# The last batch of a quantised-FFN plus attention kernel: the attention scale folded into the output weight, its product split over four PSUM banks and by head groups

### Which function is being tuned?

```python
x = L0(x, cond)                       # rms norm, gated FFN with 8-bit rows, residual
a_alpha = t @ attn_alpha_w.T          # one row of 256 for each batch
h = gamma * rmsnorm(x) + beta
x = x + a_alpha * (attention(h) @ W_o.T)
f_alpha = t @ ffn_alpha_w.T
h = f_gamma * rmsnorm(x) + f_beta
return x + f_alpha * ((silu(h @ gate_w.T) * (h @ hidden_w.T)) @ out_w.T + out_b)
```

### What was edited?

It touches the last batch alone. POOL multiplies both parts of `wo` by `aalpha`, adds them, and, after ACT's rounding copy, makes the new low part; this is done in four steps, each behind one of the first four `product_pool` of the last batch, with ACT's step behind its fourth `product_act`. The product with `wo` gets four banks, one for each token tile. Its half for head pair 0 is issued ahead of the last values; of the half for pair 1, eight matmuls follow the second kept output piece and need only the high part, and four need the low part; the third kept piece comes behind them. DVE makes pair 1's low part, and adds each tile's bank to `x1_in` in one step. `rstd_pool` goes ahead of `out_pool`. Of the two low parts behind the transposes DVE makes one and POOL the other. The first slice's products are issued with all eight matmuls on the high part first. The unread matmuls go from 10 and 12 to 7 and 5.

```diff
@@ scaled weight, in the last batch @@
+        def scaled_wo_pool(pool, step):
+            halves_of = [x_in[:, 2 * n:2 * n + 2, :, :].rearrange("p t k n -> p t (k n)") for n in range(2)]
+            scale = aalpha[:].unsqueeze(1).broadcast_to([P, GP, D])
+            if step < 2:
+                pool.wait_ge(aalpha_loaded, B * 16)
+                nc.gpsimd.tensor_tensor(halves_of[step], wo[step][:].bitcast(f32), scale, ALU.mult) \
+                    .then_inc(alpha_product, 1)
+            elif step == 2:
+                pool.wait_ge(alpha_product, 2)
+                nc.gpsimd.tensor_tensor(halves_of[0], halves_of[0], halves_of[1], ALU.add).then_inc(alpha_product, 1)
+            else:
+                pool.wait_ge(scaled_high, 1)
+                nc.gpsimd.tensor_tensor(wo[1][:], halves_of[0], wo[0][:].bitcast(f32), ALU.subtract) \
+                    .then_inc(scaled_low, 1)
+        def scaled_wo_act(act):
+            act.wait_ge(alpha_product, 3)
+            nc.scalar.activation(wo[0][:], x_in[:, 0:2, :, :].rearrange("p t k n -> p t (k n)"), ACT.Copy) \
+                .then_inc(scaled_high, 1)
@@ act_batch, behind product_act @@
+                        if not following and p[1] == 3:
+                            scaled_wo_act(act)
@@ pool_batch, behind product_pool @@
+                        if not following and p[1] < 4:
+                            scaled_wo_pool(pool, p[1])
@@ act_after @@
-                squares_act(act, B - 1, m, x1_in)
+                squares_act(act, B - 1, m, x1_in, (o_tok, o_pair)[m])
@@ pool_after @@
-            normalise_pool(pool, B - 1, GP - 1)
+            rstd_pool(pool, B - 1)
             out_pool(pool, B - 2, 1, LAST_OUT)
-            rstd_pool(pool, B - 1)
-            xf_pool(pool, B - 1, (END + 1, END + 1), (0, 1))
+            xf_pool(pool, B - 1, (END, END), (1,))
             bias_pool(pool, B - 1, x1_in)
@@ new @@
+        LAST_WO_BANKS = (psum[6], psum[7], psum[3], psum[1])
+        def last_wo_pe(pe, gp, part):
+            for t in range(T):
+                a, wp = part
+                last = nc.tensor.matmul(LAST_WO_BANKS[t][:, 0:D], split[:, 4 * a + gp, t * P:(t + 1) * P], wo[wp][:, gp, :],
+                                        start=(gp == 0 and part == PARTS[0]), stop=(gp == GP - 1 and part == PARTS[-1]))
+                if gp == GP - 1 and part == PARTS[-1]:
+                    last.then_inc(last_wo_full, 1)
+        def last_x2_dve(dve, t):
+            if t == 0:
+                dve.wait_ge(x1_loaded, B * 16)
+            dve.wait_ge(last_wo_full, t + 1)
+            last = nc.vector.tensor_tensor(x1_in[:, t, :], x1_in[:, t, :], LAST_WO_BANKS[t][:, 0:D], ALU.add)
+            if t % HALF == HALF - 1:
+                last.then_inc(x2_done[t // HALF], 1)
+        def first_hidden_pe(pe, c, use):
+            pe.wait_ge(f_in_high, KD * (c + 1))
+            for n in range(2):
+                pe.wait_ge(pair_free[n], credited(pair_free[n], use))
+            for parts in (PARTS[:2], PARTS[2:]):
+                if parts == PARTS[2:]:
+                    pe.wait_ge(f_in_low, credited(f_in_low, KD * (c + 1)))
+                for n, weight in enumerate((gate_w, hidden_w)):
+                    for i, (a, wp, k) in enumerate([(a, wp, k) for a, wp in parts for k in range(KD)]):
+                        last = nc.tensor.matmul(work_bank(n, 0, True)[:], weight[wp][:, k, 0:P], xf_part[a][:, k, :],
...
+                    if parts == PARTS[2:]:
+                        last.then_inc(pair_full[n], 1)
@@ pe_after @@
+            pe.wait_ge(raw_read, credited(raw_read, B * RAWS * G))
+            pe.wait_ge(pair_free[0], credited(pair_free[0], END))
+            pe.wait_ge(exp_done, credited(exp_done, B * 64 - 2))
+            pe.wait_ge(scaled_low, 1)
+            pe.wait_ge(on_low, credited(on_low, (B - 1) * GP + 1))
+            for part in PARTS:
+                last_wo_pe(pe, 0, part)
             values_pe(pe, B - 1, G - 1, T - 1)
-            for pieces in OUT_PIECES[LAST_PIECES:]:
-                for t, half in pieces:
-                    out_pe(pe, B - 2, t, half, LAST_OUT)
-            for t in range(T):
-                wo_pe(pe, B - 1, t, END)
-            fill_last(pe, 10)
-            xf_pe(pe, B - 1, (END + 1, END + 1), last_normed_rows)
-            fill_last(pe, 12)
-            for f in range(NH):
+            rest = [piece for pieces in OUT_PIECES[LAST_PIECES:] for piece in pieces]
+            for t, half in rest[:-1]:
+                out_pe(pe, B - 2, t, half, LAST_OUT)
+            pe.wait_ge(on_high, B * GP)
+            for part in PARTS[:2]:
+                last_wo_pe(pe, GP - 1, part)
+            pe.wait_ge(on_low, credited(on_low, B * GP))
+            last_wo_pe(pe, GP - 1, PARTS[2])
+            for t, half in rest[-1:]:
+                out_pe(pe, B - 2, t, half, LAST_OUT)
+            fill_last(pe, 7)
+            xf_pe(pe, B - 1, (END, END), last_normed_rows)
+            fill_last(pe, 5)
+            first_hidden_pe(pe, B - 1, END + 1)
+            for f in range(1, NH):
                 for n in range(2):
-                    hidden_pe(pe, B - 1, n, f, END + 2, True)
+                    hidden_pe(pe, B - 1, n, f, END + 1, True)
@@ dve_after @@
+        def last_split_dve(dve):
+            dve.wait_ge(on_high, B * GP)
+            nc.vector.tensor_tensor(split[:, 4 + GP - 1, :], o_sb[:], split[:, GP - 1, :].bitcast(f32), ALU.subtract) \
+                .then_inc(on_low, 1)
+        def last_xf_dve(dve):
+            dve.wait_ge(pair_free[0], credited(pair_free[0], END + 1))
+            nc.vector.tensor_tensor(xf_part[1][:, 0, :].rearrange("p (t n) -> p t n", t=T), x_in[:, :, 0, :],
+                                    xf_part[0][:, 0, :].rearrange("p (t n) -> p t n", t=T).bitcast(f32),
+                                    ALU.subtract).then_inc(f_in_low, 1)
             normalise_dve(dve, B - 1, G - 1)
+            last_split_dve(dve)
+            for t in range(T):
+                last_x2_dve(dve, t)
+            affine_dve(dve, B - 1)
             out_dve(dve, B - 2, 1, LAST_OUT)
-            for m in range(2):
-                wo_dve(dve, B - 1, m, END)
-                x2_dve(dve, B - 1, m, END, x1_in)
-            affine_dve(dve, B - 1)
             mean_dve(dve, B - 1)
             normed_dve(dve, B - 1, x1_in, last_normed_rows)
-            xf_dve(dve, B - 1, (END + 1, END + 1), B)
+            xf_dve(dve, B - 1, (END, END), B)
+            last_xf_dve(dve)
```

More of the change, by code:

```diff
@@ L219, in cond_seq_kernel @@
         out_full = sem("out_full")
+        last_wo_full = sem("last_wo_full")
+        alpha_product = sem("alpha_product")
+        scaled_high = sem("scaled_high")
+        scaled_low = sem("scaled_low")
         out_scaled = sem("out_scaled")
@@ L1091, in x2_dve, with squares_act @@
                 .then_inc(x2_done[m], 1)
-        def squares_act(act, c, m, rows=None):
+        def squares_act(act, c, m, rows=None, junk=None):
             act.wait_ge(x2_done[m], credited(x2_done[m], c + 1))
             for t in range(m * HALF, (m + 1) * HALF):
-                last = nc.scalar.activation(scratch[m][:, (t % HALF) * D:(t % HALF + 1) * D], (rows or x2)[:, t, :],
+                last = nc.scalar.activation((junk or scratch[m])[:, (t % HALF) * D:(t % HALF + 1) * D], (rows or x2)[:, t, :],
                                             ACT.Square,
@@ L1579, in act_after @@
             for m in range(2):
-                squares_act(act, B - 1, m, x1_in)
+                squares_act(act, B - 1, m, x1_in, (o_tok, o_pair)[m])
             normed_act(act, B - 1, x1_in, last_normed_rows)
-            xf_act(act, B - 1, (END + 1, END + 1), B)
+            xf_act(act, B - 1, (END, END), B)
             for f in range(NH):
-                gate_act(act, B - 1, f, END + 2, True)
-                product_act(act, B - 1, f, END + 2, B)
+                gate_act(act, B - 1, f, END + 1, True)
+                product_act(act, B - 1, f, END + 1, B)
         def pool_before(pool):
@@ L1623, in last_out_pe @@
                 last.then_inc(out_full, 1)
-        def pe_after(pe):
-            values_pe(pe, B - 1, G - 1, T - 1)
-            for pieces in OUT_PIECES[LAST_PIECES:]:
-                for t, half in pieces:
-                    out_pe(pe, B - 2, t, half, LAST_OUT)
-            for t in range(T):
-                wo_pe(pe, B - 1, t, END)
-            fill_last(pe, 10)
-            xf_pe(pe, B - 1, (END + 1, END + 1), last_normed_rows)
-            fill_last(pe, 12)
-            for f in range(NH):
+        def first_hidden_pe(pe, c, use):
[8 more added lines that the diff above has]
+                        last = nc.tensor.matmul(work_bank(n, 0, True)[:], weight[wp][:, k, 0:P], xf_part[a][:, k, :],
+                                                start=(parts == PARTS[:2] and i == 0),
+                                                stop=(parts == PARTS[2:] and i == KD - 1))
+                    if parts == PARTS[2:]:
```

(16 more changed lines are left out.)

### Where does the old version spend its time?

One profiled execution on the slowest core, in us unless ns is written; L12 is line 12 of the kernel. 1 busy time (PEld: TensorE's weight loads), 2 busy tenths in 40 slices (PEclk: granted clock), 3 DMA queues, 4 the chain that ended last, 5 costly groups with the idle time before them and its releaser, 6 DMA issues.

```text
span 1009.0 us, 17258 instructions
## 1 busy us (share of the span) xinstructions
PE 976.4 (97%) x5447; PEld 611.4 (61%) x5447; DVE 732.4 (73%) x1214; ACT 554.3 (55%) x1159; POOL 269.5 (27%) x258
## 2 busy tenths in 40 slices
PE   5999999999899999999999999999999999999988
PEld 4777777776444555645664565556456555645677
DVE  5888878999587787687577767776876777687233
ACT  5466555454665755466465547645654755466432
POOL 1265422221100322232123313212331322123142
PEclk9999999999999999999999999999999999999999
DMA  9545556443440240213022213302130230210000
GB/s 291 134 122 130 133 135 148 108 113 77 125 87 4 71 106 10 84 53 68 12 73 71 49 41 96 68 1 84 53 68 11 79 82 15 76 42 7 11 16 21
DMA packets 93717, 75.11 MB, mean 74 GB/s; under 512 B 44880, under 2 KB 79768, under 8 KB 93664
## 3 DMA queue, kind: packets, MB, share of 16 engines
q1 hardware_dynamic: 81344, 61.36, 22.4%
q10 hardware_dynamic: 12320, 13.09, 5.3%
HBM read 27.73 MB, written 12.61 MB: 40 GB/s over the span
## 4 chain that ended last, share of the span: by engine, by line
PE 87%; DVE 4%; ACT 3%; issue 2%; DMA 1%; ACTq 1%; POOL 1%; SPq 0%; DVEq 0%; POOLq 0%
PE bank L1196 20%; PE bank L365 15%; PE bank L1007 12%; PE bank L988 12%; PE bank L1240 8%; PE raw_pair L912 4%; PE bank L837 4%; PE bank L1070 2%; PE bank L888 2%; PE bank L388 2%; DVE amax L447 1%; PE bank L1338 1%; PE bank L396 1%; DMA xk<-xT 1%; ACT probs L996 1%
## 5 line engine op out<-in xcount | busy, mean ns | idle before, releaser
L996 ACT ACTIVATE probs<-bank 128x512 f32<-128x512 f32 x512 | 277.0, 596 | 187.2 <-PE bank L988 180.9
L944 DVE TENSOR_REDUCE rowmax<-raw_pair 128x2 f32<-128x1024 f32 x224 | 273.9, 1223 | 124.2 <-PE raw_pair L912 123.9
L365 PE MATMUL bank<-up_w,xs_part 128*128 128x512 f32 x768 | 193.3, 404 | 6.4 <-issue 4.0
L988 PE MATMUL bank<-q_stack,k_stack 50*128 50x512 f32 x512 | 189.9, 448 | 2.0 <-ACT probs L996 2.0
L365 PEld LDWEIGHTS bank<-up_w,xs_part 128*128 128x128 f32 x768 | 142.9, 191 | 41.6 <-issue 6.9
L912 PE MATMUL raw_pair<-k_stack,q_stack 48*128 48x512 f32 x448 | 157.0, 449 | 0.5 <-DVE rowmax L944 0.5
L1007 PE MATMUL bank<-probs,v_ext 128*17 128x512 f32 x1024 | 134.7, 598 | 1.2 <-ACT probs L996 1.2
L1226 POOL TENSOR_TENSOR hid<-scratch,hid 128x512 fp32r<-128x512 f32 x64 | 82.4, 1288 | 197.0 <-ACT hid L1222 197.0
L988 PEld LDWEIGHTS bank<-q_stack,k_stack 50*128 50x128 f32 x512 | 77.2, 185 | 83.8 <-issue 56.2
L1196 PE MATMUL bank<-xf_part,gate_w 128*128 128x512 f32 x384 | 105.4, 409 | 0.1
L1196 PE MATMUL bank<-xf_part,hidden_w 128*128 128x512 f32 x384 | 105.4, 409 | 0.0
(11 more groups left out here) (152 smaller groups left out, 1211.0 us busy)
## 6 DMA issues: line engine op xcount, KB each, us to landing
q_stack<-split SPq DMA_DIRECT2D x54, 128.0 KB, 2.9
q_stack<-hid SPq DMA_DIRECT2D x42, 128.0 KB, 2.8
k_stack<-hid SPq DMA_DIRECT2D x42, 128.0 KB, 2.9
xk<-xT SPq DMA_DIRECT2D x32, 128.0 KB, 2.8
xt<-x_tok SPq DMA_DIRECT2D x32, 128.0 KB, 2.6
x_spill<-x1t ACTq DMA_DIRECT2D x32, 128.0 KB, 2.5
xa_spill<-xa ACTq DMA_DIRECT2D x32, 128.0 KB, 2.3
x_in<-xa_spill SPq DMA_DIRECT2D x8, 512.0 KB, 4.9
```

The lines of the kernel that those rows point to most:

```text
L365: last = nc.tensor.matmul(bank[j][:], xs_part[a][:, m % 2, k, :], up_w[w][:, k, col + j * W:col + (j + 1) * W], start=(i == 0), stop=(i == ...
L944: nc.vector.reduce_max(rowmax[:, e:e + RAWS + 1:RAWS], raw_pair[:], AX.X).then_inc(raw_read, 1)
L988: nc.tensor.matmul(score_bank[c % 3][:], k_stack[rows, slot, kt * P:(kt + 1) * P], q_stack[rows, slot, :], start=True, stop=True).then_inc ...
L996: nc.scalar.activation(probs[:, (kt % 2) * J + j, :], score_bank[c % 3][:], ACT.Exp).then_inc(exp_done, 1)
```

### What were the times without the change?

| | |
|---|---|
| median of 3 runs | 1012.31 us (1009.54 to 1014.88) |
| the profiled execution | 1010.83 us, its span 1009.0 us |
| mean granted TensorE clock | 0.997 |
| PE busy | 976.4 us, 97% of the span |
| DVE busy | 732.4 us, 73% |
| ACT busy | 554.3 us, 55% |
| POOL busy | 269.5 us, 27% |
| chain that ended last | PE 87%, DVE 4%, ACT 3%, issue 2%, others 1% or less |

### What happened to the run time?

About level: a run takes 0.29% less time than it did.

The kernel after takes 1009.02 us (median of 15 runs, 1005.55 to 1010.48) against 1011.38 for the kernel before beside it (15 runs, 1009.54 to 1014.88). The ratio, here that of the means, is 0.9971, with a 95% interval of 0.9959 to 0.9984: 2.9 us less, between 1.6 and 4.1. The medians lie 2.4 us apart. The profiled execution took 1008.86 us, its span 1007.1.

A forecast was written before the change was run, and what follows sets the result against it. PE work bounds most of the run, but the end is set by a 19.9 us engine-to-engine chain in the last batch. 2.55 - 0.79 + 2.53 = 4.29 gained; 1012.31 - 4.3 = 1008.0 us, range 1005.5 to 1011.0.

The forecast's parts named there:

- the prediction's bound of 0.5%: Whole run: a measurement tells 0.5%, 5.1 us, from no change; chances faster 0.35, slower 0.04, the rest 0.61.
- the rival in which the clock falls: PE stands still 2.25 us ahead of the transposes, clock falls again; 3.3 gained, 1009.0 us; chance 0.26.
- Pair 0's product, 0.4 lost: Ahead of the last values: pair 0's twelve matmuls overrun PE's gap and delay the values by 0.4; bounds 0.2 to 0.8.
- DVE's low part, hidden by 0.4: Pair 1: DVE's 0.70 low part is hidden by 0.4 behind eight high-part matmuls; needing POOL's 1.30 would cost 0.2.
- No scaling step, 2.55 gained at the power: Last batch: four one-step DVE additions of 0.43; POOL's power ends at 963.92 instead of 966.47, 2.55 gained.
- POOL's new order, 0.79 given back: After the power: `out_pool` holds DVE's two normed tiles, transposes at 965.70 instead of 964.91; 0.79 lost, bounds 0 and 0.95.
- DVE isn't held: Rival: DVE's normed tiles start before POOL's addition reads, and POOL waits; 5.1 gained, 1007.2 us; chance 0.20.
- Behind the transposes, 2.91 to the first hidden matmul: From transposes' start to hidden product: 2.91 instead of 5.44 before, set by ACT emptying the later bank; 2.53 gained.
- Clock full throughout: Expected in the profile after: TensorE's clock stays full throughout, as the forecast of 4.29 gained assumed; forecast's chance 0.50.
- the hidden stage grew beyond 22 us: Sign named in advance: the prediction would be wrong if the hidden stage grew beyond 22 us; 21.98 before.
- The price of the fall, 1.0: Behind the transposes: five fills at half clock cost 1.2, 0.5 covered, hidden matmuls 0.23 each; 0.7 to 1.5, say 1.0.
- Work under the batch, nothing: Under the last batch: POOL's four steps of about 1.29 and ACT's 0.64 copy cost nothing; failing cover holds DVE up to 1.3.

The follow-up runs named there:

- POOL waits: Kernel after, with POOL's addition to batch B - 2's last half (`out_pool`) waiting until the rows are normed; ratio 0.9961 to the kernel before.
- fifteen fills: Kernel after, with 15 unread matmuls instead of 7 ahead of the transposes, nothing else; ratio 0.9976 to the kernel before.
- low part on POOL: Kernel after, with pair 1's low part made by POOL again instead of DVE; ran once, no ratio, last output product 38.82 us behind the last exponentials' start.
- the kernels with POOL's wait: Kernel after with `out_pool` waiting for the normed rows: with seven unread matmuls ahead of the transposes ratio 0.9961, with eleven 0.9958, to the kernel before.
- pair 0 behind the values: Kernel after, pair 0's twelve matmuls moved behind the last values and first kept output piece, unread matmuls ahead of transposes 7 to 1; ratio 0.9980.
- scale on DVE: Kernel after without the scaled weight: no steps for it under the batch, DVE multiplies each bank by `aalpha` before adding; ratio 0.9990 to the kernel before.
- POOL's old order: Kernel after with `out_pool` ahead of `rstd_pool` again; ran once, no ratio, last output product 38.83 us behind the last exponentials' start.
- the mean-first kernel: Kernel after, pair 0's product behind the last values, `out_pool` waiting for normed rows, DVE's mean ahead of `out_dve`, seven unread matmuls; ratio 0.9961 to the kernel before.
- the kernel before with eighteen fills: Kernel before, with 18 unread matmuls instead of 10 ahead of the transposes, nothing else; ratio 1.0000 (0.9985 to 1.0015).

### Why was the prediction right, and where it was wrong?

The time came at 1009.02 where 1008.0 was forecast, inside the range. The gain is under the prediction's bound of 0.5%, the likeliest of its three outcomes, though the interval of 0.9959 to 0.9984 leaves out 1, so the kernel is faster. The tail is 3.47 us shorter in the profiles, not 4.29. That the time hit the 1009.0 of the rival in which the clock falls is chance: that rival took a gain of 3.3 from 1012.31, while the kernel before now ran at 1011.38 and the medians lie 2.4 apart. The range, 5.5 us wide, ends 0.4 below that 1011.38, so a time inside it says little about the steps. By the prediction's own steps:

- *Pair 0's product, 0.4 lost:* right. The values came 0.38 later, and 0.37 and 0.38 came back in the two kernels that undid the move.
- *DVE's low part, hidden by 0.4:* right that it is hidden, with 0.27 to spare. The bound of 0.2 for POOL's length was too small: 0.43.
- *No scaling step, 2.55 gained at the power:* 2.66 measured. The one-step addition alone is worth 1.82 of it.
- *POOL's new order, 0.79 given back:* right, with 0.72. DVE was held for 0.99, the transposes for only 0.72, because ACT's copies take 0.91 beside DVE's own 0.62 and would have ended next. The rival "DVE isn't held" is refuted by the 1.61 and by the 0.62 when POOL waits.
- *Behind the transposes, 2.91 to the first hidden matmul:* 3.01. The new start was right, but the old one was read from the chain, at 972.90, and by its own start the first hidden matmul of before came at 972.73. A chain counts a matmul behind a busy PE from the end of the one before it, and one behind an idle PE from its start. So 0.17 of the 2.53 was never there.
- *Clock full throughout:* wrong, and this is the step that failed. The fall came as the second rival described it, with a standstill of 2.22 where it had worked out 2.25. The prediction gave that rival 0.26 because the gap was shorter than the one before the earlier fall; in these profiles the clock fell behind 2.22 and 2.26 as well as behind 2.52. With it came a sign that the prediction had named: the hidden stage grew beyond 22 us, to 22.89, which is 0.91 above the 21.98 of the sum. Of this, 0.17 are the counting above, 0.66 the fall (22.23 with fifteen fills), and 0.08 stay unexplained.
- *The price of the fall, 1.0:* 0.62 (38.46 against 37.84). The rival charged 0.7 for the five fills at half clock; in the kernel after they cost nothing, as PE then waits for ACT's second bank anyway, and only the first four hidden matmuls paid. Where the fall began earlier (low part on POOL), the price was much the same, 0.57, but paid ahead of them.
- *Work under the batch, nothing:* right, 65.51 against 65.59. The contact that the prediction named, DVE held by one of the new steps, didn't occur: DVE's instructions beside them are as long as in the kernel before. DVE's product at 921.53 took 1.55 us (0.43 at 958.18 in the tail) beside POOL's low part of the FFN, but it did so in the kernel before too (1.55 at 919.97). New is only that the POOL step queued behind that low part took 1.47, where the other three took 1.28; it started while DVE's product was still running. PE went on meanwhile.

The account closes: 4.29 forecast, less 0.17 of counting, is 4.12; the kernel with fifteen fills, which has the forecast's clock, is 4.09 shorter. That is closer than the steps are, as their misses nearly cancel: there the power comes 0.11 and the transposes another 0.05 sooner than forecast, then 0.11 are lost up to the first hidden matmul and 0.08 behind it. Less 0.62 for the clock, that is the 3.47 of the kernel after. The interval of the runs, 1.6 to 4.1, holds the 3.47, and the 4.29 lies just outside it.

The Trainium skill ("SBUF — State Buffer", Who interferes with whom) has it that the port pair is held for a whole instruction and that the order of issue decides who stands still. By that rule the order of issue alone gave the two cases of the prediction, and the trace agrees with the one that was forecast: POOL's record starts 0.06 ahead of DVE's and DVE pays 0.99, while POOL's own 1.26 is not lengthened. The trace doesn't show the whole of it: POOL's record runs for 1.20 more when DVE's starts, and DVE paid 0.21 less. No run here had DVE start first.

What stays open: what the four banks and the split by head pairs give by themselves, as every edited kernel but the one made from the kernel before keeps both; why some tails run their last output product at 2.83 us for 24 matmuls and others at 2.72 (below), and whether the kernels with POOL's wait beat the kernel after. Their intervals, 0.9947 to 0.9974 and 0.9942 to 0.9974, overlap with its 0.9959 to 0.9984, though their tails are 1.3 to 1.4 us shorter.

### What carries over to other kernels?

When an instruction is moved behind the one that sets the end, look at what else is released at that moment: the next in its queue starts then as well, and may hold a neighbour on a shared port; a wait that costs nothing keeps it back. When a serial tail is shortened, look at each stretch in which PE still stands still, and don't take the clock for full because the gap became a little shorter. And an instruction that waits for filler work must not stand in a queue ahead of one on the path: in the kernel with pair 0 behind the values it turned a gain of 0.37 into a loss of 0.81.

### What did the runs show of the hardware that was not expected?

The granted clock fell where PE had stood still ahead of the transposes for 2.22 (after), 2.26 (low part on POOL), 2.52 (before), 2.61 (POOL's old order), 3.47 (pair 0 behind the values) and 4.00 us (scale on DVE). It stayed full where that was 1.58 (POOL waits) or less. These are single profiles, and the fall isn't certain: of the 62 executions of the kernel before that ran beside the experiments, five show a mean clock of 1.000, where one fall like that of its profile (four microseconds at 0.57) would leave 0.998. Of the 15 executions of the kernel after none is above 0.998. In the kernel after it fell a microsecond after PE had started again, with pair 0 behind the values and with the low part on POOL 0.4 us after; in the one with the scale on DVE it was low already when PE started, and the eight transposes took 1.97 instead of 1.09.

It also falls upstream, in places that differ from one profile to the next. In six of the twelve there is no low stretch ahead of the tail, or only one that begins by 40 us: in these the last exponentials start between 952.82 and 954.60. The other six have one or more low stretches later on (248 to 256 in the kernel after, 804 to 812, 888 to 900, and the ten microseconds shown above): in these they start between 954.25 and 960.38. So a good part of the scatter of single executions is likely the clock's. That is read from single profiles; no run here tests it.

The last output product runs at 2.72 us for 24 matmuls in most tails and at 2.83 in three (the mean-first kernel, POOL's old order and the kernel before with eighteen fills), all at a granted clock of 1.00. One line of the chain of the mean-first kernel:

```profile
990.02 2.83 PE bank L1667 x24
```

Four times 0.11 us, 0.45 in all, took part of what that kernel had gained. The cause stays open.
